# Light attention of the second layer: value and output weights multiplied ahead, division before the turn

**Profiler page.** The page is one execution under the profiler, slowest core; times in us unless marked ns, Lnnn a source line. Parts: engine busy times, 40 slices in busy tenths (PEclk is TensorE's granted clock), DMA queues, the critical chain, the costliest instruction groups (busy, mean ns, idle before and its releaser), DMA issues. The chain is left out here.

```text
span 1171.3 us, 20841 instructions
## 1 busy us (share of the span) xinstructions
PE 990.5 (85%) x7827; PEld 667.9 (57%) x7882; DVE 765.8 (65%) x2109; ACT 468.7 (40%) x829; POOL 45.4 (4%) x59
## 2 busy tenths in 40 slices
PE   1478898989898899748989898998988876899997
PEld 1234455555555555313766666675756665788886
DVE  5396777877787765286656574756698755455643
ACT  0115565757565466525524242442424211223231
POOL 5100010100101000010000000000000000000000
PEclk8588999999999999969999999999999955899996
DMA  7322313022222300000000000000000000000000
GB/s 188 79 61 35 65 34 72 29 58 51 36 60 41 62 11 3 1 2 3 1 1 1 1 1 1 1 1 1 3 1 1 1 1 1 1 19 10 19 10 18
DMA packets 34916, 28.85 MB, mean 25 GB/s; under 512 B 5248, under 2 KB 33632, under 8 KB 34816
## 3 DMA queue, kind: packets, MB, share of 16 engines
q1 hardware_dynamic: 30400, 23.84, 9.4%
q10 hardware_dynamic: 4416, 3.67, 1.2%
HBM read 18.10 MB, written 8.45 MB: 23 GB/s over the span
## 5 line engine op out<-in xcount | busy, mean ns | idle before, releaser
L655 DVE TENSOR_REDUCE l_mx<-ps 128x1 f32<-128x512 f32 (+3 forms) x352 | 210.3, 635 | 71.1 <-PE ps L496 69.4
L589 ACT ACTIVATE l_PT<-ps 128x512 f32<-128x512 f32 x320 | 180.4, 594 | 74.0 <-PE ps L516 72.9
L492 PE MATMUL ps<-l_kS,l_qS 128*128 128x256 bf16 (+3 forms) x489 | 120.4, 307 | 11.6 <-issue 8.4
L512 PE MATMUL ps<-l_qS,l_kS 128*128 128x128 bf16 (+3 forms) x480 | 109.1, 296 | 0.5 <-ACT l_PT L589 0.3
L530 PE MATMUL ps<-l_PT,l_va 128*32 128x512 f32 (+3 forms) x1024 | 89.1, 444 | 6.9 <-ACT l_PT L589 6.9
L496 PE MATMUL ps<-maskb,identb 128*128 128x128 bf16 (+2 forms) x352 | 87.8, 250 | 1.6 <-issue 0.5
L492 PEld LDWEIGHTS ps<-l_kS,l_qS 128*128 128x128 bf16 x512 | 46.0, 99 | 75.4 <-DVE l_mx L655 35.7
L516 PE MATMUL ps<-maskb,identb 128*128 128x256 bf16 (+1 forms) x320 | 80.9, 253 | 2.2 <-issue 0.7
L1172 PEld LDWEIGHTS ps<-l_lv,l_PT 128*128 128x128 f32 x512 | 66.7, 207 | 21.6 <-issue 13.9
L1172 PE MATMUL ps<-l_lv,l_PT 128*128 128x65 f32 x512 | 67.9, 290 | 6.5 <-ACT l_PT L1279 3.3
L512 PEld LDWEIGHTS ps<-l_qS,l_kS 128*128 128x128 bf16 x512 | 45.2, 99 | 38.1 <-ACT l_PT L589 9.0
(11 more groups left out here) (288 smaller groups left out, 1871.9 us busy)
## 6 DMA issues: line engine op xcount, KB each, us to landing
by_feature<-l_part SPq DMA_DIRECT2D x16, 384.0 KB, 2.5
l_qS<-by_feature SPq DMA_DIRECT2D x96, 64.0 KB
l_kS<-by_feature SPq DMA_DIRECT2D x96, 64.0 KB
out_dram<-xs SPq DMA_DIRECT2D x8, 256.0 KB, 2.3
w<-in_L_ffn_W_dram ACTq DMA_DIRECT2D x2, 256.0 KB, 11.4
nat<-in_L_ffn_wkv_heavy_dram SPq DMA_DIRECT2D x1, 512.0 KB, 10.2
xs<-in_L_attn_x_dram SPq DMA_DIRECT2D x1, 512.0 KB, 12.6
wkvl<-in_L_ffn_wkv_light_dram ACTq DMA_DIRECT2D x1, 512.0 KB, 7.7
```

The lines of the kernel that those rows point to most:

```text
L492: pe.matmul(ps[:, bank, x * N:(x + 1) * N], lhsT=q[:, h, qt * P:(qt + 1) * P], rhs=k[:, h, 0:N], start=x == 0, stop=False)
L512: pe.matmul(ps[:, bank, c:c + N], lhsT=kS[a][:, h, kt * P:(kt + 1) * P], rhs=qS[a][:, h, kt * P:S], start=c == 0, stop=False)
L589: act.activation(PT[:, n % PT_SLOTS, :], ps[:, BANK_S + n % SLOTS, :], ACT.Exp).then_inc(exped, 1)
L655: dve.tensor_reduce(mx[:, grp % 2, qt, heads[0]:heads[-1] + 1], ps[:, BANKS_MAX[(b * N_MAX + n) % 3], 0:len(heads) * (qt + 1) * P].rearran ...
```

**Old kernel.**

| what | value |
|---|---|
| time, median of 3 runs | 1177.24 us (1174.54 to 1178.64) |
| the profiled execution: its time / its span | 1173.03 us / 1171.3 us |
| TensorE matmul busy in the span | 990.5 us (85%) |
| VectorE / ScalarE busy in the span | 765.8 us (65%) / 468.7 us (40%) |
| mean granted TensorE clock (1 is full speed) | 0.921 |
| granted clock between 940 and 960 us | 0.50 |

**Task.**

```python
x = L0_attn_x                                   # 8 x 512 x 128
xn = layernorm(x)
x = x + L0_attn(xn) + L0_ffn(xn)
xn = layernorm(x)
x = x + L1_attn(xn) + L1_ffn(xn)                # Chebyshev attention; light and heavy attention

def light_local_attn(x, gamma, wq, wkv, wo):    # part of L1_ffn: 8 heads of 64, windows of 128
    xn = rmsnorm(x, gamma)
    q = xn @ wq
    k, v = jnp.split(xn @ wkv, 2, axis=-1)
    q, k, v = (win(q) * SCALE, win(k), win(v))
    attn = softmax(einsum('bwhid,bwhjd->bwhij', q, k), axis=-1)
    out = einsum('bwhij,bwhjd->bwhid', attn, v)
    return merge_heads(out) @ wo
```

**Patch.** Before the loop, each head's value weights (128 x 64) are multiplied by its output weights (64 x 128); the products lie in the expert weights' buffers. Values are projected by these products to 8 heads x 128 columns. Per window VectorE takes the minimum of the negated scores, ScalarE takes one exponential per head with its row sum, VectorE divides all eight, TensorE turns them, ScalarE copies them, and weighing sums the heads in PSUM straight into the output. The last turn has a plan of its own with scores in two sets of banks, and picks and cuts are spread otherwise over the turns.

```diff
-TURN_SLOTS = 11
-PICKED = {B - 3: 10, B - 2: 12, B - 1: PICKS - 22}
+TURN_SLOTS = 13
+PICKED = {B - 4: 9, B - 3: 9, B - 2: 10, B - 1: PICKS - 28}
+CUT_TURNS = B - 4
...
-GAPS = {"scores": 4, "turned_scores": 3, "weigh": 2, "turn_out": 2, "project_out": 0.4}
+GAPS = {"scores": 4, "divide": 1.7, "turned_scores": 1.6, "weigh": 4}
...
+def last_l1_plan():
+    order = ["scores 0", "scores 1", "divide 0", "turned_scores 0", "divide 1", "turned_scores 1", "scores 2", "weigh 0", "pick",
+             "scores 3", "weigh 1", "divide 2", "turned_scores 2", "pick", "divide 3", "turned_scores 3", "weigh 2", "pick", "pick",
+             "place 0", "weigh 3", "place 1"]
...
-        lv = [m.sb(f"lv{a}", [P, T, HL, HDL + 1]) for a in range(2)]
+        lv = [m.sb(f"lv{a}", [P, T, HL, P]) for a in range(2)]
+        wvo = [g.w1[:].rearrange("p e f -> p (e f)"), g.w2[:].rearrange("p c d -> p (c d)")]
...
         @block.tensor
         def _(pe):
+            for c in range(4):
+                ins = pe.transpose(ps[:, 4, c * P:(c + 1) * P], g.wkvl[:, 512 + c * P:512 + (c + 1) * P], g.ident[:])
+            ins.then_inc(wv_turned, 1)
+            pe.wait_ge(wv_copied, 1)
+            for h in range(HL):
+                c, par = divmod(h, 2)
+                rows = slice(64 * par, 64 * par + 64)
+                ins = pe.matmul(ps[:, 5 + par, c * P:(c + 1) * P], lhsT=wvT[rows, c * P:(c + 1) * P],
+                                rhs=g.wol[rows, c, :], start=True, stop=True)
+            ins.then_inc(wvo_made, 1)
+            pe.wait_ge(wvo_copied, 1)
...
                     elif name == "local_v":
-                        ins = pe.matmul(full, lhsT=xlT[:, tok], rhs=g.wkvl[:, 512:1024], start=True, stop=True)
+                        t, half = divmod(n, 2)
+                        ins = pe.matmul(full, lhsT=xlT[:, t * P:(t + 1) * P], rhs=wvo[half], start=True, stop=True)
...
                     elif name == "turned_scores":
-                        pe.wait_ge(below_made, upto(b, T, n + 1))
-                        for par in range(2):
-                            for c in range(4):
-                                ins = pe.transpose(ps[:, par, c * P:(c + 1) * P], below[:, par, c, :], g.ident[:])
+                        pe.wait_ge(divided, upto(b, T, n + 1))
+                        for h in range(HL):
+                            ins = pe.transpose(ps[:, score_banks(i, n) + h // 4, (h % 4) * P:(h % 4 + 1) * P], share[:, h, :],
+                                               g.ident[:])
...
                     elif name == "weigh":
...
                         for h in range(HL):
-                            c, par = divmod(h, 2)
-                            ins = pe.matmul(ps[:, 2 + par, c * (HDL + 1):(c + 1) * (HDL + 1)], lhsT=PT[:, par, c * P:(c + 1) * P],
-                                            rhs=lv[a][:, n, h, :], start=True, stop=True)
+                            par, c = divmod(h, 4)
+                            ins = pe.matmul(ps[:, out_bank(n), 0:P], lhsT=PT[:, par, c * P:(c + 1) * P], rhs=lv[a][:, n, h, :],
+                                            start=h == 0, stop=h == HL - 1)
                         ins.then_inc(pv_done, 1)
-                    elif name == "turn_out":
...
-                    elif name == "project_out":
...
# ScalarE
+                    elif name == "scores":
+                        act.wait_ge(least_made, upto(b, T, n + 1))
+                        act.wait_ge(st_made, upto(b, T, n))
+                        for h in range(HL):
+                            ins = act.activation(share[:, h, :],
+                                                 ps[:, score_banks(i, n) + h // 4, (h % 4) * P:(h % 4 + 1) * P], ACT.Exp,
+                                                 bias=least[:, n % 2, h:h + 1], scale=-1.0, accum_out=e_sums[:, n % 2, h:h + 1])
+                        ins.then_inc(exped, 1)
                     elif name == "turned_scores":
...
-                        act.activation(PT[:], ps[:, 0:2, :], ACT.Exp).then_inc(exped, 1)
-                    elif name == "turn_out":
...
+                        act.copy(PT[:], ps[:, first:first + 2, :]).then_inc(copied, 1)
# VectorE
                     elif name == "scores":
...
-                        link(dve.tensor_reduce(mx[:], scores, AX.X, ALU.max))
...
+                        dve.tensor_reduce(least[:, n % 2, :], ps[:, first:first + 2, :].rearrange("p b (c k) -> p (b c) k", c=4),
+                                          AX.X, ALU.min).then_inc(least_made, 1)
+                    elif name == "divide":
+                        dve.wait_ge(exped, upto(b, T, n + 1))
+                        link(dve.reciprocal(rsum[:], e_sums[:, n % 2, :]))
+                        dve.tensor_tensor(share[:], share[:],
+                                          rsum[:].rearrange("p (h a) -> p h a", a=1).to_broadcast([P, HL, P]),
+                                          ALU.mult).then_inc(divided, 1)
                     elif name == "weigh":
-
                         dve.wait_ge(pv_done, upto(b, T, n + 1))
...
-                    elif name == "project_out":
...
+                        dve.tensor_tensor(x_t, ps[:, out_bank(n), 0:P].rearrange("p (a d) -> p a d", a=1), x_t, ALU.add).then_inc(x_made, 1)
```

More of the change, by code:

```diff
@@ L856, in routing_slots @@
         slots = [[f"pick {n}"] for n in range(first, first + PICKED[i])]
-        if i == B - 3:
+        if i == CUT_TURNS:
             slots = [["score 0"], [], [], []] + slots
-        elif i == B - 1:
-            slots += [["place 0"], ["place 1"]]
     return [[(name, int(n)) for name, n in (step.split() for step in slot)] for slot in slots]
 def over(steps, slots, end):
-    spread, each = [], len(slots) / end
+    spread = []
     for k, step in enumerate(steps):
-        for slot in slots[int(k * each):int((k + 1) * each)] if k < end else ():
+        for slot in slots[len(slots) * k // end:len(slots) * (k + 1) // end] if k < end else ():
@@ L869, in over @@
             spread.extend(slot)
         spread.append(step)
-    return spread if end < len(steps) else spread + [step for slot in slots[int(end * each):] for step in slot]
+    return spread
 FRONT = ([("turn_xn", 0), ("turn_xr", 0), ("cheb_k", 0), ("cheb_q", 0), ("cheb_v", 0)]
          + [("local_q", c) for c in range(4)] + [("local_k", 0), ("local_k", 1)] + [("sum_keys", t) for t in range(T)]
-         + [("kv", 0), ("local_k", 2), ("kv", 1), ("local_k", 3), ("kv", 2)] + [("local_v", c) for c in range(3)] + [("cheb_out", n) for n in range(3)] + [("local_v", 3)]
+         + [("kv", 0), ("local_k", 2), ("kv", 1), ("local_k", 3), ("kv", 2)] + [("local_v", c) for c in range(5)] + [("cheb_out", n) for n in range(3)] + [("local_v", c) for c in (5, 6, 7)]
@@ L887, in l1_plan @@
+LAST_GAP = 0.4
+BESIDE = {(0, "divide"): [("keys", 0), ("keys", 1)], (0, "turned_scores"): [("keys", 2), ("queries", 0)],
+          (0, "weigh"): [("keys", 3), ("keys", 4), ("queries", 1), ("queries", 2)],
+          (1, "divide"): [("queries", 3)], (1, "turned_scores"): [("queries", 4)],
+          (3, "divide"): [("norm", 0)], (3, "turned_scores"): [("norm", 1)]}
 def l1_plan(windows, front, norm, i):
+    if i == B - 1:
+        return last_l1_plan()
+    return l1_turn_plan(windows, front, norm, i)
@@ L893, in l1_plan, with l1_turn_plan @@
+def l1_turn_plan(windows, front, norm, i):
     pieces = list(FRONT) if front else []
-    each = sum(COST.get(name, 1) for name, _ in FRONT) / (T * sum(GAPS.values()))
+    order = [("scores", 0)] + [(name, w) for w in range(T) for name in ("divide", "turned_scores", "weigh")]
+    gap = {step: LAST_GAP if step == ("weigh", T - 1) else GAPS[step[0]] for step in order}
+    each = sum(COST.get(name, 1) for name, _ in FRONT) / sum(gap.values())
     steps, due, done = [], 0, 0
[L896 to L909, removed]
+    for name, w in order:
+        if windows:
+            steps += [("scores", w + 1)] if name == "weigh" and w < T - 1 else []
+            steps.append((name, w))
+        due += gap[name, w] * each
+        beside = [step for step in BESIDE.get((w, name), ()) if (norm if step[0] == "norm" else front)]
+        while pieces and done < due - 1e-6:
+            steps.append(pieces.pop(0))
+            done += COST.get(steps[-1][0], 1)
+            steps.extend(beside[:1])
+            beside = beside[1:]
+        steps.extend(beside)
@@ L910, in l1_plan @@
     if i < -1:
         return steps
-    return over(steps, routing_slots(i), steps.index(("cheb_out", 0)) if i < B - 3 else len(steps))
+    return over(steps, routing_slots(i), steps.index(("cheb_out", 0)) if i < CUT_TURNS else len(steps))
+def last_l1_plan():
+    order = ["scores 0", "scores 1", "divide 0", "turned_scores 0", "divide 1", "turned_scores 1", "scores 2", "weigh 0", "pick",
+             "scores 3", "weigh 1", "divide 2", "turned_scores 2", "pick", "divide 3", "turned_scores 3", "weigh 2", "pick", "pick",
+             "place 0", "weigh 3", "place 1"]
```

(71 more changed lines are left out.)

73 lines of the change are left out of this document (24 added, 49 removed).

**After the run.** New time over old: 1.0257, so slower.

The changed kernel takes 1207.82 us (median of 4 runs, 1199.98 to 1221.67), against 1175.89 us for the kernel before. It is slower: 1.0257 times, with a 95% interval of 1.0185 to 1.033. This ratio is taken without the longest run (1221.67 us), the profiled one, which is in a slower state, at a mean granted clock of 0.910 against 0.921 to 0.925 in the other three.

The account below looks back on a forecast made before the run. TensorE was taken to set the pace in the second layer's full turns; 11 us saved there plus 15 in the last turn, minus 6 for first turn and weight products, gave 20 us less, 1157 us; range 1140 to 1176 us.

Parts of the forecast that it names:

- TensorE sets the pace; what it is spared counts there.: Second layer's full turns: TensorE busy 278.9 of 300 us, ScalarE 117 us, so work TensorE is spared or given counts.
- the 11 us forecast: Seven full turns: 5.8 us less per turn from the windows, 4.3 us more for values; 1.5 us saved each.
- Eight exponentials at 0.4 us each, and 8 us of matmuls to cover minimum, exponentials and division.: ScalarE, each window: over 3 us of exponentials with sums; matmuls between scores and their turn should cover the chain.
- The eight exponentials block ScalarE's queue and evictions come late; 5 us lost per turn.: Full turns: TensorE runs out of free banks; 35 us lost in seven, ending near 1192 us; chance of slower 0.13.
- Doubled values: Values in each turn: eight wide matmuls instead of four, eight more records of 0.54 us, 4.3 us more.
- Last turn in pairs, with picks moved forward: Last turn: two windows at 21 us, where one takes 14.4 us, with ten selections cut to four; 15 us saved.
- First turn and weight products: First turn, which has only the front, and weight products at the start: perhaps 6 us added.
- the bank form of the loss that the prediction named: Full turns: evictions behind the eight exponentials come late and TensorE runs out of free banks; 5 us lost per turn.

**Why the prediction was wrong.**

Forecast were 1157 us, 20 us less; measured 1207.82 us, 32 us more than 1175.89. The main cause: in the changed order of steps, work that TensorE waits for, made late by eight exponentials in place of one, stands in the in-order queues of ScalarE and VectorE behind work that is itself waiting. At the start of each full turn ScalarE waits for VectorE's minimum of the scores and takes eight exponentials before it evicts the next batch's tokens; TensorE stands 3.7 us in each of seven turns (26.1 us; 2.3 us in the kernel before) and comes back mostly at half clock. That it is the order is shown: with the tokens' eviction put ahead of window 0's exponentials, and three divisions moved ahead of other work on VectorE, the kernel took 1.0008 times the time before (0.9965 to 1.0051) in place of 1.0257, with nothing of the computation changed, and the full turns came from 424.7 to 388.3 us. Moving the tokens' eviction alone gave 1.0091. The length of the block is the other handle on the same loss: with one exponential in place of eight in the changed kernel's own order (subtraction and row sums left out) the ratio was 1.0105.

Point by point:

- "TensorE sets the pace; what it is spared counts there." This step, the ground of the whole sum, failed. A busy share of 93% (278.9 of 300 us) held only while its operands came in time. TensorE was spared work: with the order mended it is busy 335.3 us in seven turns, against 344.0, near the 11 us forecast. But it stood idle 73.5 us in the changed kernel and 53.0 us in the mended one, against 30.3 us before. How little slack the old kernel had is shown by eight exponentials in place of one in the kernel before, nothing else changed: 1.0321 times the time (1.0238 to 1.0405), though ScalarE had been busy only 117 of 300 us.
- "Eight exponentials at 0.4 us each, and 8 us of matmuls to cover minimum, exponentials and division." The size was not too small: the block took 2.75 us, 0.34 us each. What failed is that the sum took durations end to end and no queues. Between the exponentials' end and the division VectorE's queue has other steps: in window 1 of one turn the exponentials end at 713.9 us and the division begins at 717.2 us, and in between VectorE takes products and a step of the routing, for which it stands 1.59 us idle until TensorE has summed. TensorE waited 21.6 us in seven turns for the divided scores, and with a single exponential in place of eight 27.3 us; only moving the divisions forward took this wait away (24.7 to 5.0 us).
- "The eight exponentials block ScalarE's queue and evictions come late; 5 us lost per turn." This was named as the strongest way to the other side, at 35 us in seven turns, and is what happened, at 50.4 us in the profile of the changed kernel (7.2 us per turn). It stood outside the sum, with a chance of about one in eight, though the list of steps puts the exponentials right before the eviction. Its form was in the main another than running out of banks: the largest waits, 26.1 us for the tokens and 21.6 us for the divided scores, are for TensorE's next operands. Waits for a free PSUM bank rose as well, from 5.5 us in the kernel before to 19.1 us (6.1, 5.5, 4.7 and 2.8).
- Half clock in the full turns was not in the sum at all. Behind the seven waits of 3.7 to 3.8 us the granted clock was 0.57 to 0.66 over 4 us; the two groups of matmuls that read the tokens there took 34.0 us in seven turns (21.4 and 12.6 us), 23.0 before (15.8 and 7.2), and 22.5 with the tokens evicted first. So of the loss at this point some 24 us are waiting and 11 us slower matmuls.
- Doubled values: 4.3 us of matmul per turn were counted, and a record costs what was counted (0.55 us against 0.54). With the values' matmuls and copies at half width the kernel came to 1.0182, some 9 us less (not clear of the noise) where by that count 30 us of matmul were spared, and the wait for the tokens stayed 26.2 us: at most a lesser cost, not the cause.
- Last turn in pairs, with picks moved forward: 15 us forecast, 14.8 us measured (236.4 to 221.6 us from its first scores to the end), of which 11.4 lie before its last weighing (52.0 to 40.6 us). Right in size; the granted clock there rose from 0.58 to 0.75, which the forecast did not count, and neither this share nor what the six picks cost in the full turns was tried apart.
- First turn and weight products: 6 us forecast, too much. The products' matmuls fall into a wait of TensorE for the norm of the tokens, which took 15.7 us with them and 15.6 without; from there to the first window's scores it took 47.2 us in place of 45.6, 1.6 us more.

What stays open: with the order mended the full turns are still 14 us longer than before (388.3 against 374.3 us in one profile each), so the 11 us spared on TensorE never arrived, and the gain of the last turn pays for it. Of the 53.0 us that TensorE still stands idle there, 35.4 (9.3, 9.1, 6.2, 6.1 and 4.7) are waits for a free PSUM bank, behind copies of values and evictions of keys above all, in place of 5.5 before: the bank form of the loss that the prediction named. The values now fill a bank eight times per batch in place of four. Which of these waits could go was not tried. With one exponential in place of eight as well as the tokens first (subtraction and sums left out) the kernel took 0.9962 of the time before (0.9931 to 0.9993), so shorter exponentials would be another place to look.

**What to carry to other kernels.**

When a step is split so that it waits for another engine in the middle, read each in-order queue for what stands behind the new wait, and ask which of it the busiest engine needs next; that list, not the sum of durations, tells whether the cover holds. An engine at 40% load can still set the pace through the position of one step. Count a long wait of the matmul engine at more than its length: here each wait of 3.7 us was followed by matmuls mostly at half clock. Count the fills of the banks as well as the matmuls when an operand gets wider.

**What the runs showed of the hardware.**

An exponential of 128x128 on ScalarE takes 377 ns with a bias read per row and 294 ns (median) with a constant bias, the latter in the kernel before with its one exponential split into eight:

```profile
L1282 ACT ACTIVATE l_PT<-ps x256: 268/294/336, 560.1 to 1012.0; 128x128 f32<-128x128 f32 x128
```

The Trainium skill, "ScalarE: Activation LUTs", section "What ACT_TABLE_LOAD costs", puts a bias from memory at about 93 ns; the two kernels here differ by 83 ns, so the trace agrees roughly. Each row sum adds a read of the accumulator, 217 ns in the changed kernel, that mostly overlaps: in the timelines the exponentials start every 0.34 us with the row bias and every 0.25 us with the constant one. One exponential over all 1024 columns took 1023 ns; eight with their sums took 2.75 us with the row bias and 2.0 us with the constant one.

Also unexpected was that waits of like length did not cost the same. In the kernel before with eight exponentials, TensorE waited 1.7 us for the evicted Chebyshev outputs in each of seven turns; one of these waits was followed by 7 us at granted clocks of 0.59 and 0.50, the other six by 7 us at full clock. In the changed kernel with one exponential the waits of 1.8 to 1.9 us for the tokens were followed by 4 us at 0.57 in one turn and at 1.00 in six. All seven waits of 3.7 to 3.8 us in the changed kernel itself were followed by 0.57 to 0.66. With the tokens evicted first, waits of 1.0 and 1.4 us in one stretch were followed by 6 us at full clock:

```profile
694.00:700.00 6.00, 6.00 (x45) 4.49 (x43) 2.61 (x8) 4.57 (x14) 0.00 (x0) 1.00 0.01 3
```

The runs do not tell what makes the difference among the shorter waits.
